# Four-tile routes, five experts prepared ahead, direct scatters, and VectorE's adds in layer 1

### What is the reference?

```python
x = x + _L0_xattn_ref(_layernorm(x), ctx_1024)          # tril(K K^T) Q + Q
x = x + _L0_ffn_ref(_layernorm(x), w12, w3, gate_w)     # 2 of 8 experts a token
x = x + _L1_xattn_ref(_layernorm(x), ctx_1024, ctx_1024, mask)
x = x + _L1_ffn_ref(_layernorm(x), w1, b1, w2, b2)      # rounded rows, ternary weights

# _L0_ffn_ref
topk_scores, topk_idx = jax.lax.top_k(scores, 2)        # scores: x times gate_w
topk_probs = jax.nn.softmax(topk_scores, axis=-1)
hidden = jax.nn.silu(h1) * h2                           # h1, h2: halves of x times w12[e]
expert_out = jnp.einsum('bteh,edh->bted', hidden, w3)
y = jnp.sum(total_probs[..., None] * expert_out, axis=-2)
```

### Which lines change?

All routes have four tiles. Experts 0 to 4 are split by ScalarE and VectorE in the five steps from the last z on, one a step, and GpSimd splits only experts 5 to 7. Blocks 0 to 21 are still stored, fetched and scattered, with fetches from block 16 on; blocks 22 to 70 are scattered straight from `expert_out`, which has two buffers. In layer 1 VectorE does both adds of each tile, the norms take 16 links instead of 21 and come in five batches, and some reads and feed-forward links stand at other places.

```diff
-DIRECT = NB - 4
+DIRECT = 22
+PRE = 5
...
-        ROUTES = ((0, 4), (4, 8), (8, 16), (16, 24), (24, 28), (28, 32))
+        ROUTES = tuple((t, t + Q) for t in range(0, T, Q))
+        prepared = tuple(range(last_z[-1], last_z[-1] + PRE))
...
-                    if t == ROUTES[-1][0]:
-                        pool.wait_ge(w_high, 1)
-                        pool.wait_ge(w_low, 2)
-                        pool.sem_inc(w_ready, 1)
                     scatter(t)
+                pool.wait_ge(w_high, PRE)
+                pool.wait_ge(w_low, 3 * PRE)
+                pool.sem_inc(w_ready, PRE)
...
-                def high_w12():
+                def high_w(e):
 
                     act.wait_ge(scaled, SCALE)
-                    a.activation(part12(0, 0), raw12(0), ACT.Copy, scale=wsc[:, 0:1]).then_inc(w_high, 1)
+                    act.wait_ge(squared, 2 * E)
+                    after(act, w_low, 3 * (e - 1) + 1 if e else 0)
+                    a.activation(part12(e, 0), raw12(e), ACT.Copy, scale=wsc[:, e:e + 1]).then_inc(w_high, 1)
+                    act.wait_ge(w3_in0, 16)
+                    after(act, w3_in, 16 * (E - 1) if e else 0)
+                    a.activation(W3H[:, e, :, :].rearrange("p c d -> p (c d)"),
+                                 W3L[:, e, :, :].bitcast(F32).rearrange("p c d -> p (c d)"), ACT.Copy).then_inc(w3_high, 1)
...
-                    if s == T + 4:
-                        high_w12()
+                    if s in prepared:
+                        high_w(prepared.index(s))
...
-                def high_w3():
-                    dve.wait_ge(w3_in0, 16)
-                    dve.wait_ge(squared, 2)
-                    v.tensor_copy(W3H[:, 0, :, :], W3L[:, 0, :, :].bitcast(F32)).then_inc(w3_high, 1)
-
-                def low_w():
-                    dve.wait_ge(w3_high, 1)
-                    v.tensor_tensor(W3L[:, 0, :, :], W3L[:, 0, :, :].bitcast(F32), W3H[:, 0, :, :].bitcast(F32),
+                def low_w(e):
+                    dve.wait_ge(w_high, e + 1)
+                    after(dve, w_low, 3 * e - 1 if e else 0)
+                    for half in range(2):
+                        cols = slice(half * 2 * H, (half + 1) * 2 * H)
+                        v.scalar_tensor_tensor(out=part12(e, 1)[:, cols], in0=raw12(e)[:, cols], scalar=wsc[:, e:e + 1],
+                                               in1=part12(e, 0)[:, cols], op0=ALU.mult, op1=ALU.subtract).then_inc(w_low, 1)
+                    dve.wait_ge(w3_high, e + 1)
+                    v.tensor_tensor(W3L[:, e, :, :], W3L[:, e, :, :].bitcast(F32), W3H[:, e, :, :].bitcast(F32),
                                     ALU.subtract).then_inc(w_low, 1)
-                    dve.wait_ge(w_high, 1)
-                    v.scalar_tensor_tensor(out=part12(0, 1), in0=raw12(0), scalar=wsc[:, 0:1],
-                                           in1=part12(0, 0), op0=ALU.mult, op1=ALU.subtract).then_inc(w_low, 1)
...
-                    if s == T + 4:
-                        high_w3()
-                    if s == T + 5:
-                        low_w()
+                    if s in prepared:
+                        low_w(prepared.index(s))
...
-        FETCH0 = 44
+        FETCH0 = 16
...
-                        for _ in range(2 + j % 2):
+                        for _ in range(3):
...
-                for e in range(1, E):
+                for e in range(PRE, E):
...
-        LINKS = NORM_N + 2
+        LINKS = 16
+        NORMS = ((0, Q), (Q, R)) + tuple((t, t + R) for t in range(R, T, R))
+        norm_of = [[t0 <= t < t1 for t0, t1 in NORMS].index(True) for t in range(T)]
+        taken_at = {s: [t for t in ((R + s, R + Q + s) if s < Q else (R + Q + s,)) if t < T] for s in range(T)}
+        summed = [(t, n) for t0 in (0, Q) for n in range(2) for t in range(t0, t0 + Q)]
+        summed += [(t, n) for s in range(T) for n in range(2) for t in taken_at[s]]
+        sums_done = {tn: i + 1 for i, tn in enumerate(summed)}
...
-                for t in range(R):
+                for t in range(0, R, 2):
                     load(t)
-                    if t >= Q:
-                        load_rows(t)
-                for t in range(R, 2 * R):
+                    load(t + 1)
+                    for n in ((4, 5, 6, 7), (8, 9), (10, 11), ())[t // 2]:
+                        load_rows(n)
+                for t in range(R + Q, 2 * R):
...
-                def sum_first(t):
-                    pool.wait_ge(r_in[t % R], 16 * (t // R) + 16)
-                    pool.tensor_tensor(X1[:, t, :], X1[:, t, :], rows[:, t % R, 0, :], ALU.add).then_inc(x2_half, 1)
-
-                def sum_second(t):
-                    pool.wait_ge(x2_half, t + 1)
-                    pool.tensor_tensor(X1[:, t, :], X1[:, t, :], rows[:, t % R, 1, :], ALU.add).then_inc(x2_made, 1)
...
-                sum_first(0)
-                for t in range(T):
-                    if t + 1 < T:
-                        sum_first(t + 1)
-                    sum_second(t)
+                pool.memset(b3[:, :].bitcast(F32), 0.0).then_inc(magic_made, 1)
+                pool.memset(ialT[:, :, :].bitcast(F32), 0.0).then_inc(magic_made, 1)
...
-                def moments_x(i, k):
-                    apart(dve, x2_made, R * i + (k + 1))
-                    v.bn_stats(stt[:, k, :], x_row(i, k)).then_inc(x2_stat, 1)
-
-                def norms(i, half):
-
...
+                def sum_own(t, n):
+                    dve.wait_ge(r_in[t % R], 16 * (t // R) + 16)
+                    after(dve, x2_own, sums_done[t, 0] if n else 0)
+                    v.tensor_tensor(X1[:, t, :], X1[:, t, :], rows[:, t % R, n, :], ALU.add).then_inc(x2_own, 1)
+
+                def moments_x(t):
+                    dve.wait_ge(x2_own, sums_done[t, 1])
+                    v.bn_stats(stt[:, t, :], X1[:, t, :]).then_inc(x2_stat, 1)
+
+                def norms(b):
+
+                    part = slice(*NORMS[b])
+                    dve.wait_ge(x2_stat, part.stop)
+                    ch = Chain(dve, norms_made, LINKS * b)
+                    s_in = stt[:, part, :]
+                    n = part.stop - part.start
...
+                    ch.post(v.tensor_scalar(qsc[:, part], r, -0.375 / 16.0, None, ALU.mult))
+                    yield
+                    ch.join()
+                    ch.post(v.scalar_tensor_tensor(out=qbi[:, part], in0=m, scalar=-0.5, in1=qsc[:, part],
                                                    op0=ALU.mult, op1=ALU.mult))
                     assert ch.n == LINKS
...
-                def front(i, half):
-                    for k in range(half * Q, (half + 1) * Q):
-                        moments_x(i, k)
-
                 def group(i):
 
 
                     for k in range(R):
-                        half, m = divmod(k, Q)
-                        if m == 0:
-                            if i < NR - 1 or (i == NR - 1 and half == 0):
-                                chain = norms(i, 1) if half == 0 else norms(i + 1, 0)
-                            else:
-                                chain = normed[1] if i == NR - 1 else normed[2]
+                        s = R * i + k
+                        chain = coming[CHAIN_AT[s]] if s in CHAIN_AT else iter(())
+                        f = normed[FFN_AT[s]] if s in FFN_AT else iter(())
                         at_tile(masked, i, k, 1)
-                        advance(chain, 1)
-                        advance(chain, 1)
+                        for t in taken_at.get(s, ()):
+                            sum_own(t, 0)
+                        advance(chain, 2)
+                        advance(f, 1)
                         at_tile(add_out, i, k, 4)
-                        advance(chain, 1)
+                        advance(chain, 2)
+                        advance(f, 1)
+                        for t in taken_at.get(s, ()):
+                            sum_own(t, 1)
                         at_tile(invert, i, k, 3)
                         advance(chain, 1)
+                        advance(f, 1)
                         at_tile(moments_x3, i, k, 5)
-                        advance(chain, 1 if m < 3 else LINKS)
-                        at_tile(moments_x, i, k, -R)
...
-                front(0, 0)
-                advance(norms(0, 0), LINKS)
-                b1_parts()
-                front(0, 1)
+                CHAIN_AT = {s: b for b, s0 in enumerate((0, 4, 12, 20)) for s in range(s0, s0 + 3)}
+                CHAIN_AT = {s: b + 1 for s, b in CHAIN_AT.items()}
+                FFN_AT = {s: n for n, s0 in enumerate((15, 23, 31)) for s in range(s0, s0 + 5)}
+                coming = [norms(b) for b in range(len(NORMS))]
+                for t0 in (0, Q):
+                    for n in range(2):
+                        for t in range(t0, t0 + Q):
+                            sum_own(t, n)
+                    for t in range(t0, t0 + Q):
+                        moments_x(t)
+                    if t0 == 0:
```

(95 more changed lines are left out.)

4 lines of the change are left out of this document (1 added, 3 removed).

### Where does the old version spend its time?

The page is one execution under the profiler, slowest core; times in us unless marked ns, Lnnn a source line. Parts: engine busy times, 40 slices in busy tenths (PEclk is TensorE's granted clock), DMA queues, the critical chain, the costliest instruction groups (busy, mean ns, idle before and its releaser), DMA issues.

```text
span 785.5 us, 17954 instructions
## 1 busy us (share of the span) xinstructions
PE 584.3 (74%) x5923; PEld 501.0 (64%) x5923; DVE 547.8 (70%) x1512; ACT 375.4 (48%) x720; POOL 409.3 (52%) x463
## 2 busy tenths in 40 slices
PE   4778736008999999999889888930667775789996
PEld 3667625007989899899888877830455552555654
DVE  7886745155898888866454454505889786999995
ACT  2597624003344344343333233310546856999992
POOL 1034264579999999920545545537584004644430
PEclk9785855557999999999999999965677787999998
DMA  6995141232233222233578877829393200011111
GB/s 207 366 374 192 56 143 56 81 136 43 57 69 64 62 63 63 62 62 77 157 175 188 167 172 185 174 72 298 83 357 104 89 21 0 8 35 41 35 41 61
DMA packets 107071, 92.24 MB, mean 117 GB/s; under 512 B 56835, under 2 KB 96515, under 8 KB 105958
## 3 DMA queue, kind: packets, MB, share of 16 engines
q1 hardware_dynamic: 100502, 73.25, 33.2%
q0 software_dynamic: 6480, 17.83, 7.5%
HBM read 48.93 MB, written 32.81 MB: 104 GB/s over the span
## 4 chain that ended last, share of the span: by engine, by line
PE 33%; DVE 23%; issue 8%; SPq 4%; DMA 4%; ACT 4%; another core or an unknown queue 1%; POOL 1%; DVEq 0%; ACTq 0%; POOLq 0%
PE banks L994 19%; PE banks L1007 10%; DVE ffn_amax L1760 4%; DVE h_rounded L1789 3%; DMA z_turned<-z_rows 2%; PE banks L1482 1%; DVE hidden_T_low L1092 1%; SPq L899 1%; DVE neg_scores L1623 1%; PE banks L1474 1%; ACT q_neg L1370 1%; DVE ffn_amax L1725 1%; SPq L908 1%; SPq L896 1%
## 5 line engine op out<-in xcount | busy, mean ns | idle before, releaser
L994 PE MATMUL banks<-z_turned,w_of_block 128*128 128x128 f16 x3408 | 212.8, 223 | 34.1 <-DMA z_turned<-z_rows 26.3
L994 PEld LDWEIGHTS banks<-z_turned,w_of_block 128*128 128x128 f16 x3408 | 197.8, 100 | 41.7 <-issue 38.7
L1086 DVE SCALAR_TENSOR_TENSOR hidden_T<-banks,blk_inv,silu_T 128x512 f32<-128x512 f32 x71 | 53.3, 751 | 116.0 <-PE banks L994 75.7
L964 POOL DMA_INDIRECT rows_of_tokens<-w_last_in,row_tokens x67 | 76.2, 1137 | 99.2 <-DMA w_last_in<-expert_rows 83.3
L453 POOL DMA_INDIRECT z_rows<-z_parts,places_in_regions x64 | 64.7, 1010 | 105.1 <-DVE z_parts L775 75.8
L1047 ACT ACTIVATE hidden_T_high<-hidden_T 128x512 fp32r<-128x512 f32 x71 | 44.9, 632 | 139.0 <-DVE hidden_T L1086 130.6
L1078 DVE COPY w_of_block<-w_parts 128x4096 f16 x71 | 100.2, 1412 | 7.7 <-issue 7.7
L1007 PE MATMUL banks<-w_low,hidden_T_high 128*128 x284 | 86.6, 305 | 12.2 <-DVE hidden_T_low L1092 11.4
L1007 PE MATMUL banks<-w_high,hidden_T_high 128*128 x284 | 81.4, 287 | 7.8 <-DMA z_turned<-z_rows 6.4
L1007 PE MATMUL banks<-w_high,hidden_T_low 128*128 x284 | 80.5, 283 | 0.0
L1040 ACT ACTIVATE silu_T<-banks,blk_inv 128x512 f32<-128x512 f32 x71 | 48.8, 687 | 62.8 <-PE banks L994 50.2
(11 more groups left out here) (245 smaller groups left out, 1389.9 us busy)
## 6 DMA issues: line engine op xcount, KB each, us to landing
expert_rows<-expert_out SPq DMA_DIRECT2D x67, 128.0 KB
w_last_in<-expert_rows SPq DMA_DIRECT2D x67, 128.0 KB
expert_rows_in<-rows_of_tokens SPq DMA_DIRECT2D x32, 256.0 KB, 5.2
w_parts<-in_w SPq DMA_DIRECT2D x7, 1024.0 KB, 7.2
x_rows<-in_x SPq DMA_DIRECT2D x8, 512.0 KB
c_T<-in_ctx_turned SPq DMA_DIRECT2D x16, 256.0 KB
w_low<-in_w SPq DMA_DIRECT2D x8, 512.0 KB, 8.7
c_T_in<-in_ctx_turned SPq DMA_DIRECT2D x32, 128.0 KB, 2.8
```

What stands on the lines that cost most here:

```text
L964: pool.indirect_dma_start(token_rows[:, :], to, stage[:, k, :], None).then_inc(moved_out[k], 16)
L994: mm = pe.matmul(PS[:, 1 + half + 2 * u, hc * P:(hc + 1) * P], win[:, u, wp, c, at:at + P], zturn[:, j % ZB, k, :], start=(n == 0), stop=( ...
L1086: v.scalar_tensor_tensor(out=g[:, :], in0=PS[:, 2 + 2 * u, :], scalar=blk_inv[:, j:j + 1], in1=s[:, :], op0=ALU.mult, op1=ALU.mult).then_i ...
```

### What were the times without the change?

| what | us |
|---|---|
| median of 3 runs (lowest, highest) | 787.87 (786.4, 790.54) |
| profiled execution, its own time | 787.28 |
| span of its profile | 785.5 |
| TensorE matmul busy | 584.3 (74%) |
| VectorE busy | 547.8 (70%) |
| GpSimd busy | 409.3 (52%) |
| ScalarE busy | 375.4 (48%) |

### What did the forecast say?

Time goes in stages with their own limits: GpSimd's scatters end routing, TensorE limits the experts, GpSimd's adds hold layer 1's start. 788 - 5 - 19 - 13 = 751 us, between 727 and 773 us 8 times in 10.

### What happened to the run time?

The kernel now needs 5.6% less time.

The kernel takes 744.2 us (median of ten runs, 737.4 to 749.4) against 787.1 us before (782.6 to 790.6): a ratio of 0.9444, 95% interval 0.9405 to 0.9483, or about 43 us less.

A forecast was written before the change was run, and what follows sets the result against it.

The forecast's parts named there:

- Routing, forecast 5 us less: End of routing, GpSimd's chain of 36 scatters: 5 us off, uncertain by 8.
- The stated reason: Routing: routes of four tiles let tiles 8 to 11 and 16 to 19 go earlier, so GpSimd's chain meets less backlog.
- The feared price: Routing: VectorE prepares five experts, not one, before the last places, 3.6 us each, 14 us more, partly in idle time.
- Experts, forecast 19 us less from 30 slow blocks becoming 9: Expert stage: thirty late blocks lost about 0.9 us each, nine still do; some 19 us come back.
- The mechanism: Experts: late blocks slow with DMA engines 79% busy; fetches now cover about nine middle blocks, 45 stores and fetches vanish.
- Layer 1, forecast 13 us less at its start and nothing after it: Layer 1: VectorE adding instead of GpSimd takes 13 us off the start; the other tiles roughly even out.
- Both terms of the start: Layer 1's start: no read waits on GpSimd, and VectorE's 0.65 us links cost a third; together 13 us.
- roughly paid by half as many links: Layer 1, the other tiles: 64 adds moved to VectorE are about offset by half as many links.
- The way to a slower end: Experts: direct scatters not clearing their buffer within two blocks stall ScalarE, then TensorE, 1 us in 49 blocks: 800 us; slower 0.04.

### Why was the prediction right?

The main cause of the 43 us is that the experts' results are no longer handed out in one bunch over the last 27 blocks. With the old hand-out alone put back the kernel took 766.9 us, half of the gain gone; with the same 67 stores, fetches and scatters spread at about one a block it took 748.9 us, with nearly the whole gain kept. Layer 1 gave most of the rest: with only its old form put back the kernel took 758.9 us. The routes gave least: with the old ones it took 751.0 us.

- **Routing, forecast 5 us less.** The last scatter of this stage landed 5.9 us earlier. Some of that was luck of the execution that was profiled: in eight traces with the new routes it landed at 166.5 to 172.2 us, 170.1 on average, in two with the old ones at 174.0 and 174.6, so about 4 us are the routes'. The stated reason held: with the old routes alone put back, GpSimd still worked off a backlog without a pause until 171.6 us. The feared price, four more experts split by VectorE ahead of the last places, was mostly paid in time in which VectorE had stood idle: before, it had waited 15.2 us for the ranks of one route there. Part of the price came back another way: beside the splitting a scatter took up to 2.1 us in place of 0.97.

- **Experts, forecast 19 us less from 30 slow blocks becoming 9.** The stage fell by 24.4 us. The arithmetic was right: blocks ran at 5.2 us each from 365 to 500 us before, at 5.1 us while 22 blocks were handed out after, and at 4.35 us in the 46 blocks behind them. The mechanism was only half named. The prediction had the slow blocks where DMA engines were 79% busy with stores, fetches and scatters, and had them become fewer because the fetches cover fewer blocks and 45 stores and fetches vanish. Nothing had to vanish: with every store and fetch kept and only spread out, the gain was there. Nor do the bytes alone explain it: with an eighth of the stored and fetched bytes, still bunched, the kernel's ratio to the one before was 0.964, between the old hand-out's 0.972 and the changed kernel's 0.944, and with an eighth of the scattered bytes the kernel took 781.8 us. What counts is how many hand-outs fall on one block: the late blocks cost 4.8 us with bunched stores and fetches alone, where TensorE waited for the reads of coming blocks, 4.9 us with bunched scatters alone, where it stood in short gaps of no visible cause, and 5.6 us with both. The five prepared experts matter because they free GpSimd at 238 us and not at 339 us, so that it can start early; that is read from the order of GpSimd's work, and no run kept the old preparation beside the new hand-out. By themselves they quickened the early blocks from 4.35 to 4.19 us, and the bunch at the end took those 6 us back.

- **Layer 1, forecast 13 us less at its start and nothing after it.** The start fell by 10.1 us and the attention by 5.8 us. Both terms of the start were there, the first in another form. The prediction had reads that wait on GpSimd; in fact GpSimd's second add of the fourth tile stood in its program behind the first add of the fifth, and so behind the fifth tile's read (issued at 534.37 us before, 3.94 us to its landing):

```profile
534.37 3.94 DMA expert_rows_in<-rows_of_tokens
...
538.37 0.72 POOL x_rows L1307
539.09 0.69 POOL x_rows L1311
```

  That was worth about 4 us. The norm takes 2.8 us for 16 links in place of 9.7 us for 21 (about 7 us), since most of its links fell from 0.65 to 0.16 us; the moments ahead of it take about 1 us more. That VectorE's adds are "roughly paid by half as many links" was too careful: the attention was 5.8 us shorter. With layer 1's old form put back all of it returned, 26.9 us to the first normed rows and 101.6 us of attention.

- **The way to a slower end did not come.** Direct scatters cleared the two output buffers in time: ScalarE waited for one only once in the direct blocks, for 7.6 us.

The sum, 751 us, lay 7 us above the measured 744 us: the experts (24.4 against 19) and layer 1 (15.9 against 13) were a little small, routing was about right.

Not settled: why TensorE stands in short gaps, at times after four or five matmuls and with its block at hand, while scatters are bunched. Nor was it shown why scatters of 16 rows, issued 1.14 us apart in place of 1.27, cost more than whole ones.

### What carries over to other kernels?

Before cutting the bytes of background transfers, look at when they fall. Here work that follows each block of the main loop cost little at about one a block and much at two or three, and with all 67 stores, fetches and scatters kept but begun 28 blocks earlier, the kernel took 748.9 us where leaving two thirds of the stores and fetches out as well gave 744.2. What keeps such work from starting early may be another job of its engine, so ask which engine can take that job in an idle stretch. And where a slow engine adds beside a chain of tiny operations on VectorE, count the chain's links at the rate the rows show in that stretch, not at the rate they show elsewhere.

### What did the runs show of the hardware that was not expected?

**Fewer bytes bought little.** A scatter of 128 rows took GpSimd 0.97 us and one of 16 rows 0.84 us; with fetches alone the DMA share was 0.54 and a block took 4.8 us, with scatters alone 0.42 and 4.9 us. The Trainium skill, page "DMA: Bandwidth & Descriptors", section "Anatomy of one DMA — SWDGE (gpsimd) path", gives a DMA that GpSimd issues a constant part of about 2.0 us and adds only its bytes over 436 GB/s, by which 128 KB would be some 0.3 us more (an estimate from that page). The trace agrees in size: the last direct scatter landed 2.4 us after its issue. That section speaks of one DMA's latency, and not of what many at once do to the other engines.

**Two waits that ended with a burst of scatters.** In routing before the change, TensorE's ranks were done at 135.8 us, but VectorE went on only at 148.8. VectorE's timeline:

```profile
133.22 0.43 DVE L697 TENSOR_TENSOR z_parts<-work,z_parts 128x256 f16<-128x256 f32 x1 [2.37 <-ACT z_parts L503]
148.81 0.19 DVE L765 TENSOR_TENSOR route_work<-banks,region_row 128x32 f32<-128x32 f32 x1 [15.17 <-remote]
```

GpSimd's last of 16 scatters in a row was issued from 145.3 to 146.3 us. After the change the bursts are of 8, and the longest such wait of VectorE for ranks is 3.6 us, ended 1.5 us behind a burst. But a burst alone does not do it: with the old routes alone put back GpSimd scattered from 123.8 to 171.6 us with pauses of 0.3 us only, TensorE's ranks were done at 133.1 us, and VectorE, which was splitting weights until then, took them up at 140.1 us in the midst of the burst without a wait. What ended the long wait was not found.

**VectorE beside GpSimd.** Most links of layer 1 were slow while GpSimd added: at 547.5 us, as GpSimd turned to filling a tile with zeros, two-input links fell from 0.65 to 0.16 us in mid-chain. The Trainium skill, page "SBUF — State Buffer", section "Who interferes with whom", says that VectorE with two inputs in that memory contends with a GpSimd instruction that reads it, and not with one that only writes. The trace agrees in those links; a one-input link (`q_scales`, 0.96 us) was held up all the same beside the filling, which the page allows for some one-input operations.

It went the other way in routing. Of GpSimd's scatters beside VectorE's splitting, those that began within 0.1 us behind a VectorE instruction with two inputs (128x1024, 1.22 us) took about twice their usual 0.97 us:

```profile
147.50 1.22 DVE L715 TENSOR_TENSOR w_low<-w_low,w_high 128x1024 fp32r<-128x1024 f32 x1
147.54 2.13 POOL L455 DMA_INDIRECT z_rows<-z_parts,places_in_regions  x1 [0.30 <-issue]
```

So did three more in the changed kernel (2.03 us each) and five with the old routes put back (1.96 to 2.03 us).
